# A graph layer's two adjacency products: how the first is blocked and its result turned

## What was changed

Each row tile of the first product is now two matmuls with the same weights, one for each half of the panel's columns, into the two column halves of one bank; panels alternate between two banks. No sum of halves is left, so `turn_back` and its copy go: VectorE turns the 128 x 256 result by 32 x 32 blocks from PSUM into `g_turn`, and ScalarE spreads it with 16 copies of 32 x 256. All ten groups of the next panel are gathered in one block after 10 scatter rounds (in the first slot, ahead of all of them).

```diff
@@ scalar
             def spread_g(k):
-                b = k % 2
-                act.wait_ge(p1_done, groups * (k + 1))
-                if k:
-                    act.wait_ge(gb_done, k)
-                nc.scalar.copy(gT[:], acc1[:, :]).then_inc(gT_ok, 1)
-                act.wait_ge(gb_done, k + 1)
+                act.wait_ge(g_turned, k + 1)
                 if k >= 2:
                     act.wait_ge(p2_done, k - 1)
-                nc.scalar.copy(g_rep[:, b, 0:OWN, :], gb_ps).then_inc(g_ok, 1)
                 for c in range(2):
-                    nc.scalar.copy(g_rep[half(c), b, OWN:2 * OWN, :], gb_ps[half(1 - c)]).then_inc(g_ok, 1)
-                act.wait_ge(g_ok, G_COPIES * k + 3)
-                for q in range(QUADS):
-                    nc.scalar.copy(g_rep[quad(q), b, 2 * OWN:4 * OWN, :],
-                                   g_rep[quad((q + 1) % QUADS), b, 0:2 * OWN, :]).then_inc(g_ok, 1)
+                    for q in range(QUADS):
+                        for a in range(2):
+                            nc.scalar.copy(g_rep[quad(q), k % 2, OCT * c:OCT * (c + 1), Q * a:Q * (a + 1)],
+                                           g_turn[quad(2 * c + a), :].rearrange("p (s i) -> p s i", i=Q)
+                                           ).then_inc(g_ok, 1)
@@ vector
+            def turn_g(k):
+                dve.wait_ge(p1_done, groups * (k + 1))
+                if k:
+                    dve.wait_ge(g_ok, G_COPIES * k)
+                nc.vector.transpose(g_turn[:], acc1[k % 2]).then_inc(g_turned, 1)
...
             turn_pre(n_pre - 2)
+            turn_g(0)
             turn_pre(n_pre - 1)
             for k in range(1, panels):
-                for g in range(groups):
+                for g in range(7):
+                    turn(k, g)
+                turn_g(k)
+                for g in range(7, groups):
                     turn(k, g)
@@ tensor
             def gather(k, g):
                 pe.wait_ge(loaded[k % 2][g], 16 * (k // 2 + 1))
-                if k and g == 0:
-                    pe.wait_ge(gT_ok, k)
+                if k >= 2 and g == 0:
+                    pe.wait_ge(g_turned, k - 1)
                 for t in range(GROUP * g, GROUP * (g + 1)):
-                    i = nc.tensor.matmul(acc1[half(t % 2), :], e_sb[:, t, :], nat[:, k % 2, t, :],
-                                         start=(t < 2), stop=(t >= tiles - 2))
+                    for c in range(2):
+                        i = nc.tensor.matmul(acc1[k % 2][half(c), :], e_sb[:, t, :],
+                                             nat[:, k % 2, t, WH * c:WH * (c + 1)],
+                                             start=(t == 0), stop=(t == tiles - 1))
                 i.then_inc(p1_done, 1)
-            def turn_back(k):
-                pe.wait_ge(gT_ok, k + 1)
-                if k:
-                    pe.wait_ge(g_ok, G_COPIES * k)
-                for m in range(OWN):
-                    i = nc.tensor.matmul(gb_ps[:, m, :], gT[:, P * m:P * (m + 1)], ident2[:], start=True, stop=True)
-                i.then_inc(gb_done, 1)
...
                 if r == 0:
                     pe.wait_ge(turned, groups * (k + 1))
-                    pe.wait_ge(g_ok, G_COPIES * k + 1)
+                    pe.wait_ge(g_ok, G_COPIES * k + G_COPIES // 2)
                 if r == 4:
+                    if k:
+                        pe.wait_ge(lo_done, k)
                     pe.wait_ge(g_ok, G_COPIES * (k + 1))
...
-            pe.wait_ge(ident2_ok, 1)
-            turn_back(0)
-            for g in range(4):
+            for g in range(groups):
                 gather(1, g)
-            for r in range(4):
-                scatter(0, r)
-            for g in range(4, groups, 2):
-                gather(1, g)
-                gather(1, g + 1)
-                for r in range(2 * g - 4, 2 * g):
-                    scatter(0, r)
-            scatter(0, 16)
-            turn_back(1)
-            for r in range(17, ROUNDS):
+            for r in range(ROUNDS):
                 scatter(0, r)
             for k in range(1, last):
-                for r in range(4):
+                for r in range(SPLIT):
                     scatter(k, r)
-                for g in range(0, groups, 2):
+                for g in range(groups):
                     gather(k + 1, g)
-                    gather(k + 1, g + 1)
-                    for r in range(4 + g, 6 + g):
-                        scatter(k, r)
-                scatter(k, 14)
-                turn_back(k + 1)
-                for r in range(15, ROUNDS):
+                for r in range(SPLIT, ROUNDS):
                     scatter(k, r)
```

More of the change, by code:

```diff
@@ L17 @@
 BLOCKS = W // Q
-OWN = BLOCKS // QUADS
+OCT = BLOCKS // 2
+WH = W // 2
 GROUP = SUB
@@ L21 @@
 MAIN = 16
-SHIFTS = (0, 2, 1, 3)
 ROUNDS = 20
+SPLIT = 10
 PRE_GROUPS = [4, 4, 4, 4, 8, 8, 8]
@@ L59, in gnn_kernel @@
         g_rep = sb("g_rep", [P, 2, BLOCKS, d])
-        gT = sb("gT", [P, W])
+        g_turn = sb("g_turn", [P, WH])
         ident = sb("ident", [P, P])
@@ L97, in gnn_kernel @@
         h_lo = bank[4:6]
-        acc1 = bank[6]
-        gb_ps = bank[7][:, 0:OWN * d].rearrange("p (m c) -> p m c", c=d)
+        acc1 = [bank[6][:, 0:WH], bank[7][:, 0:WH]]
         e_ps = bank[7][:, :].rearrange("p (t c) -> p t c", c=d)
@@ L130, in gnn_kernel @@
         p1_done = sem("p1_done")
-        gT_ok = sem("gT_ok")
-        gb_done = sem("gb_done")
+        g_turned = sem("g_turned")
         g_ok = sem("g_ok")
@@ L150, in gnn_kernel @@
         block = ctx.enter_context(nc.Block())
-        G_COPIES = 7
+        G_COPIES = 16
         def quad(q):
@@ L423, in gather @@
                 pe.wait_ge(loaded[k % 2][g], 16 * (k // 2 + 1))
-                if k and g == 0:
-                    pe.wait_ge(gT_ok, k)
+                if k >= 2 and g == 0:
+                    pe.wait_ge(g_turned, k - 1)
                 for t in range(GROUP * g, GROUP * (g + 1)):
-                    i = nc.tensor.matmul(acc1[half(t % 2), :], e_sb[:, t, :], nat[:, k % 2, t, :],
-                                         start=(t < 2), stop=(t >= tiles - 2))
+                    for c in range(2):
+                        i = nc.tensor.matmul(acc1[k % 2][half(c), :], e_sb[:, t, :],
+                                             nat[:, k % 2, t, WH * c:WH * (c + 1)],
+                                             start=(t == 0), stop=(t == tiles - 1))
                 i.then_inc(p1_done, 1)
-            def turn_back(k):
-                pe.wait_ge(gT_ok, k + 1)
-                if k:
-                    pe.wait_ge(g_ok, G_COPIES * k)
-                for m in range(OWN):
-                    i = nc.tensor.matmul(gb_ps[:, m, :], gT[:, P * m:P * (m + 1)], ident2[:], start=True, stop=True)
-                i.then_inc(gb_done, 1)
-            def column(q, i):
-                at = Q * (QUADS * (i % OWN) + (q + SHIFTS[i // OWN]) % QUADS)
-                return slice(at, at + Q)
             def main_block(k, q, c, i):
-                a = nat[quad(q), k % 2, LO + MAIN * c:LO + MAIN * (c + 1), column(q, i)]
+                a = nat[quad(q), k % 2, LO + MAIN * c:LO + MAIN * (c + 1), quad(i)]
                 return nc.tensor.matmul(h_main[q][half(c), :], g_rep[quad(q), k % 2, i, :], a,
@@ L449, in lo_block @@
             def lo_block(k, q, c, i):
-                a = nat[quad(q), k % 2, 0:LO, column(q, i)]
+                a = nat[quad(q), k % 2, 0:LO, quad(i)]
                 at = q % 2 * LO * Q
```

## The computation

```python
h = relu(layernorm(x))
u = par_u[0] * par_u[1] * (diag_u[:, None] * h[:2048] @ W_u) + h[:2048]
i = par_i[0] * par_i[1] * (diag_i[:, None] * h[2048:] @ W_i) + h[2048:]
e = concatenate([u, i])
h2 = adj @ (adj.T @ e)
out = x + layernorm(h2) * ln_gamma + ln_beta + h
```

## Baseline

| what | value |
|---|---|
| measured, median | 446.19 us |
| profiled execution: its time, its span | 445.48 us, 443.6 us |
| TensorE matmul busy | 411.5 us (93%) |
| VectorE busy | 268.2 us (60%) |
| ScalarE busy | 56.7 us (13%) |
| chain of waits: TensorE | 88% of the span |
| chain, by line: L427 (gather), L445 and L452 (scatter), L436 (`turn_back`) | 40%, 33% and 10%, 2% |
| one slot, 139.33 to 177.50 us: length, TensorE, VectorE, ScalarE busy | 38.17, 38.17, 22.53, 4.15 us |
| granted TensorE clock in that slot | 1.00 |

### Its profile

The page is one execution under the profiler, slowest core; times in us unless marked ns, Lnnn a source line. Parts: engine busy times, 40 slices in busy tenths (PEclk is TensorE's granted clock), DMA queues, the critical chain, the costliest instruction groups (busy, mean ns, idle before and its releaser), DMA issues.

```text
span 443.6 us, 10460 instructions
## 1 busy us (share of the span) xinstructions
PE 411.5 (93%) x4920; PEld 182.6 (41%) x4920; DVE 268.2 (60%) x245; ACT 56.7 (13%) x112; POOL 18.4 (4%) x27
## 2 busy tenths in 40 slices
PE   2879999999999999999999999999999999999940
PEld 2234534443444444444443444434344443445730
DVE  2789999435762772775377087448807745770066
ACT  1111130030011003003000300300030030012130
POOL 4323200000000000000000000000000000000000
PEclk9887999999999999999999999999999999999995
DMA  7999970149956964985796497589649649900012
GB/s 211 365 383 387 387 292 1 31 167 388 362 195 222 387 230 160 393 319 191 268 387 231 161 389 276 191 315 386 229 156 390 239 186 353 385 23 3 3 40 78
DMA packets 57194, 108.26 MB, mean 244 GB/s; under 512 B 3360, under 2 KB 5920, under 8 KB 57152
## 3 DMA queue, kind: packets, MB, share of 16 engines
q1 hardware_dynamic: 55552, 107.49, 67.0%
q10 hardware_dynamic: 1472, 0.05, 0.2%
q0 software_dynamic: 128, 0.07, 0.2%
HBM read 106.29 MB, written 1.31 MB: 243 GB/s over the span
## 4 chain that ended last, share of the span: by engine, by line
PE 88%; DVE 8%; ACT 2%; issue 1%; DMA 0%; DVEq 0%; ACTq 0%
PE bank L427 40%; PE bank L445 33%; PE bank L452 10%; PE bank L436 2%; DVE nat L339 2%; PE bank L419 1%; DVE e_sb L334 1%; DVE st L308 1%; DVE e_sb L332 1%; DVE nat L384 1%; DVE nat L379 1%; DVE nat L389 1%; DVE h_sb L315 1%; DVE ssq L375 1%; DVE mv L311 1%
## 5 line engine op out<-in xcount | busy, mean ns | idle before, releaser
L339 DVE STREAM_TRANSPOSE nat<-nat 128x2048 f32<-128x2048 f32 x100 | 225.1, 2290 | 131.6 <-PE bank L427 131.6
L427 PE MATMUL bank<-nat,e_sb 128*64 128x512 f32 x800 | 190.5, 618 | 3.9 <-DVE e_sb L334 3.8
L445 PE MATMUL bank<-nat,g_rep 32*64 32x512 f32 x2560 | 185.1, 593 | 0.1
L427 PEld LDWEIGHTS bank<-nat,e_sb 128*64 128x64 f32 x800 | 53.9, 140 | 114.2 <-issue 107.5
L445 PEld LDWEIGHTS bank<-nat,g_rep 32*64 32x64 f32 x2560 | 62.8, 131 | 88.8 <-issue 83.8
L452 PE MATMUL bank<-nat,g_rep 32*64 32x256 f32 x1280 | 85.4, 384 | 0.0
L452 PEld LDWEIGHTS bank<-nat,g_rep 32*64 32x64 f32 x1280 | 53.5, 131 | 10.1 <-issue 0.5
L254 ACT COPY gT<-bank 128x512 f32<-128x512 f32 x10 | 5.8, 585 | 277.8 <-PE bank L427 277.8
L263 ACT COPY g_rep<-g_rep 32x512 f32<-32x512 f32 x40 | 24.6, 616 | 1.1
L375 DVE TENSOR_REDUCE ssq<-nat 128x8 f32<-128x512 f32 x5 | 3.4, 682 | 25.3 <-ACT nat L276 25.3
L406 PE MATMUL bank<-ident,h_sb 128*64 128x128 f32 x40 | 6.9, 318 | 9.2 <-DVE h_sb L322 9.1
(11 more groups left out here) (37 smaller groups left out, 61.0 us busy)
## 6 DMA issues: line engine op xcount, KB each, us to landing
nat<-in_adj SPq DMA_DIRECT2D x100, 1024.0 KB, 12.8
result<-nat SPq DMA_DIRECT2D x5, 256.0 KB, 2.1
x_sb<-in_x SPq DMA_DIRECT2D x3, 256.0 KB, 11.7
x_sb<-in_x SPq DMA_DIRECT2D x4, 128.0 KB, 9.1
gam<-in_L_gnn_ln_gamma POOLq DMA_DIRECT2D x1, 32.0 KB, 6.7
bet<-in_L_gnn_ln_beta POOLq DMA_DIRECT2D x1, 32.0 KB, 7.4
coef<-in_L_gnn_diag_u ACTq DMA_DIRECT2D x1, 8.0 KB, 2.2
wts<-in_L_gnn_W_u ACTq DMA_DIRECT2D x1, 16.0 KB, 3.7
```

Of the source, the lines that this page charges most:

```text
L339: nc.vector.transpose(a, a).then_inc(turned, 1)
L427: i = nc.tensor.matmul(acc1[half(t % 2), :], e_sb[:, t, :], nat[:, k % 2, t, :], start=(t < 2), stop=(t >= tiles - 2))
L445: return nc.tensor.matmul(h_main[q][half(c), :], g_rep[quad(q), k % 2, i, :], a, start=(k == 0 and i == 0), stop=(k == last and i == BLOCK ...
```

## On the chip

Change in run time: -3.3%.

The changed kernel takes 432.81 us (median of 4 runs, 431.85 to 433.85) beside 447.07 us for the kernel before in the same runs: a ratio of 0.9668, 95% interval 0.9599 to 0.9737. The time fell by 14.3 us, and lies 0.8 us above the predicted range and 12.3 us above its point. One of the four runs of the kernel before took 451.07 us; over eleven further runs its median was 446.10 us, 13.3 us above the changed kernel, and the two profiled spans (443.6 and 430.5 us) differ by 13.1.

A forecast was written before the change was run, and what follows sets the result against it. TensorE was taken to bound the kernel: 2.7 us saved a slot, 21.6 us in eight slots, plus about 4 us in the first, sum 25.6 us, leaving 420.5 us, range 413 to 432.

The forecast's parts named there:

- the load's margin: Panel loads per slot: 21.7 us plus some 2 us start, needed 25 us after release; wait up to 1 us.
- Changeovers: On TensorE between first and second product: about 0.42 us each, four fewer a slot, 1.7 us saved.
- Turning matmuls: Line 436, on TensorE: their removal saves 1.04 us a slot.
- Slot without waits: A slot between two panels, 38.2 us before, was to lose 2.7 us and last about 35.5 us.
- First slot: Slot ahead of the eight: loses three blocks, two turnings and 0.8 us wait for first copy of g: about 4 us.
- the strongest way to slower: Doubled weight loads on TensorE no longer hidden behind halved matmuls: 800 more cost 53 us, 473 us; chance of slower 0.06.
- VectorE and ScalarE: Moved turns and copies stay hidden: VectorE ends 25.0 us after block start, next scatter after 26.9; ScalarE in time.

## Review

### Why the prediction was wrong

It forecast 420.5 us, from 2.7 us saved in each of eight slots and 4 us in the first. The kernel became faster, but by 14.3 us and not 25.6. The main cause: gathering a panel in one block gained about 10 us by fewer changeovers between the two products (1.27 us in each of eight slots) and gave all of it back in waits for the loads of `adj` (10.0 us); what was measured is the worth of the other part of the change, the removed turning matmuls (1.11 us a slot, 8.9 in eight) and the reordered first slot (3.8). With the gather put back into five blocks and all else as changed, the kernel takes 432.51 us, the same as with one block (432.81); with the one block alone put into the kernel before it takes 444.59 us beside 446.10.

- **The step that failed: the load's margin.** The prediction held that eight groups land 23.7 us after their release and are needed after 25, named a wait of "up to 1 us a slot", and put nothing of it into the sum. The loads took 25.6 us (169.70 to 195.26 us) in one slot and 26.9 us (131.81 to 158.66 us) in another, because the row of loads took some 4 us at its two ends beside the 21.7 at the full rate, while the first nine groups of the block were through after 15.8 us, and so 25.0 us after the release. Each slot waited: 278.0 us from the first block's start to the eighth's end, where 268.0 us was measured with half of the data left out, 10.0 us or 1.25 a slot. Of it 6.7 us shows as idle time of TensorE, in 12 waits; the rest lies in the blocks that were broken up, as a group that starts behind a wait takes 1.95 us and one within a block 1.75. With the block moved one scatter round later and nothing else changed, two waits of 0.9 us in all were left and the kernel took 425.22 us.
- **Changeovers, mis-sized.** From gaps of two rounds (2.14 us) and of four (3.86) the prediction took 0.42 us for each change between the products and back; on balance it was 0.32 (slots of 37.06 us with five blocks, 35.79 us with one and no wait: 1.27 us for four). That is some 3 us over the eight slots. The one block also brings in what the five blocks covered: round 8's wait for the end of round 7, and two changes between rounds of large matmuls and rounds with small ones. The prediction counted nothing for these, and they are the likeliest reason; no run tried it.
- **Turning matmuls: right.** 1.04 us a slot was forecast; five blocks without them made the slot 1.11 us shorter.
- **Slot without waits: nearly right.** 35.47 us by the prediction's terms, 35.79 us measured when the loads are not late.
- **First slot: right in size.** With the gather back in five blocks, the stretch from panel 0's last three groups to the first block of the next slot took 44.4 us in place of 48.2: 3.8 us less, where about 4 was forecast.
- **Weight loads: the strongest way to slower did not happen.** They doubled, at 137 ns each, but nine groups of halved matmuls took 15.76 us against 15.67 us of whole ones under the same one-block order.
- **VectorE and ScalarE: stayed hidden,** though a turn of g took 0.45 us for the 0.3 estimated, and a copy 0.40 us for 0.37. In one slot VectorE ended 25.4 us after the block's start (178.95 to 204.34 us), where 25.0 was forecast. The 26.9 us forecast to the next scatter does not fit the prediction's own slot: a slot of 35.5 us less 9 is 26.5.

The point and the waits "up to 1 us" together would have given 428.5 us. The margin was 1.3 us of 25, and the estimate of the landing was 1.9 us short, so the wait belonged into the sum. That the measured time lies close to the upper end of the range does not support the sum: the 10 us of waits were not in it.

### What to carry to other kernels

Merging small blocks of one engine's work into one pays by the changeovers saved, but it also moves the moment at which the block's data must all be there: compute the slack of each transfer from its release to its use, with the start and the end of the row of transfers and not only bytes over rate. Where a margin is a few per cent of the sum, put the wait into the forecast, and try the block a step later: here one round was worth 7.6 us. And read the chain beside the busy shares: TensorE was busy 91% of a span whose chain was to 48% loads and their issue. The chain names the limit and not its price: of that 48%, some 207 us, 10.0 us was there to be gained by loads in time.

### What the runs showed of the hardware

- Matmuls of 256 columns, in pairs on the two column halves with the weights loaded for each, kept the pace per column of those with 512, though they need twice the weight loads: nine groups in a row took 15.76 us beside 15.67.
- Eight loads of 1 MB queued at one release took 25.6 us to the last landing at 387 GB/s in between, 3.9 us more than the bytes at that rate (21.7 us). Three 0.75 us slices at the start and the last 2.5 us ran below it.
- In some slots more than the last group came late. In the slot where the loads took 26.9 us the rate was 289 to 333 GB/s from 136 to 139 us, in the midst of the row; why was not tried.
